# Softmax reciprocals of a two-layer transformer kernel: eight columns turned and spread by DMA, the second layer's norm low parts on VectorE, and a new order

## What was changed

1. The 128 x 8 reciprocals are turned as they are, in one transpose to 8 x 128. ScalarE copies that to `r_row`; one DMA writes it to device memory, and two more read each head's row of 512 back to 64 partitions of `r_sb`. The spread on GpSimd goes.
2. The low part of the norm (`norm_low`) stays on GpSimd in the first layer and goes to VectorE in the second.
3. All entries of the three tables are new numbers, so each engine runs its steps in another order; "rd" (the read back) is a new step, and "spread" is gone.

```diff
 PAIR_TIMES = {
     True: {
...
-        "max": (5.859, 6.455, 12.181, 14.856),
...
-        "recip": (21.036,),
-        "spread": (21.037,),
-        "r": (27.805,),
-        "rc": (27.51,),
...
-        "av": (23.301, 27.962),
-        "o": (34.093,),
...
+        "max": (6.281, 9.649, 14.853, 15.107),
...
+        "recip": (22.729,),
+        "r": (17.168,),
+        "rc": (16.634,),
...
+        "av": (17.625, 23.835),
+        "o": (32.844,),
+        "rd": (19.025,),
...
+            def spill_recips(g):
+                sp.wait_ge(S["r_made"], at("r_made", "rc", g))
+                sp.dma_start(r_s[g % 2].rearrange("h (t q) -> (h t) q", q=P), r_row[:, :]).then_inc(r_spilled, 16)
+
+            def spread_recips(g):
+
+                sp.wait_ge(r_spilled, 16 * (g + 1))
+                if g:
+                    sp.wait_ge(S["o_made"], at("o_made", "o", g - 1))
+                for head in range(2):
+                    sp.dma_start(r_sb[half(head), :], r_s[g % 2, head:head + 1, :].broadcast_to([DH, N])
+                                 ).then_inc(r_in, 16)
...
-            def spread(g):
...
-                pool.tensor_tensor(r_in[:, :, :, :].rearrange("p t h d -> p h t d"),
-                                   recips[:, :, :].unsqueeze(3).broadcast_to(shape4),
-                                   ones[:, 0:1].unsqueeze(2).unsqueeze(3).broadcast_to(shape4),
-                                   ALU.mult).then_inc(S["r_in_made"], 1)
...
             def recip_rows(g):
 
-                pe.wait_ge(S["r_in_made"], at("r_in_made", "spread", g))
+                pe.wait_ge(S["recip_made"], at("recip_made", "recip", g))
                 claim("r", g)
-                for t in range(QT):
-                    ins = pe.transpose(pj("r", g)[:, t * P:(t + 1) * P],
-                                       r_in[:, t, :, :].rearrange("p h d -> p (h d)"), ident[:, :])
-                ins.then_inc(S["pj_full"], 1)
+                pe.transpose(pj("r", g)[0:2 * QT, 0:P], recips[:, :, :].rearrange("p h t -> p (h t)"), ident[:, :]
+                             ).then_inc(S["pj_full"], 1)
...
                 if g:
-                    act.wait_ge(S["o_made"], at("o_made", "o", g - 1))
-                act.copy(r_sb[:, :], pj("r", g)).then_inc(S["r_made"], 1)
+                    act.wait_ge(r_spilled, 16 * g)
+                act.copy(r_row[:, :], pj("r", g)[0:2 * QT, 0:P]).then_inc(S["r_made"], 1)
...
+            def norm_low(u, n):
+
+                f, hi, lo = (h_f, h_hi, h_lo) if n == 0 else (h2_f, h2_hi, h2_lo)
+                dve.wait_ge(S["h_hi_made"], at("h_hi_made", "high", u, n))
+                dve.tensor_tensor(lo[:, :], f[:, :], hi[:, :].bitcast(F32), ALU.subtract).then_inc(S["hlo_dve"], 1)
...
                 dve.wait_ge(S["av_done"], at("av_done", "av", g, KT - 1))
-                dve.wait_ge(S["r_made"], at("r_made", "rc", g))
+                dve.wait_ge(r_in, 16 * 2 * (g + 1))
```

More of the change, by code:

```diff
@@ L92 @@
     True: {
[L93 to L101, removed]
-        "max": (5.859, 6.455, 12.181, 14.856),
-        "exp": (2.732, 2.755, 2.76, 2.888, 10.554, 10.834, 12.021, 12.69),
-        "recip": (21.036,),
-        "spread": (21.037,),
-        "r": (27.805,),
-        "rc": (27.51,),
-        "t": (18.285, 18.847, 19.601, 20.042, 20.219, 20.337, 22.986, 24.863),
@@ L109 @@
-        "tc": (17.01, 17.445, 17.503, 19.383, 19.523, 19.599, 22.646, 25.908),
-        "av": (23.301, 27.962),
-        "o": (34.093,),
+        "q": (-29.315,),
+        "rot_q": (-19.441,),
+        "hi_q": (-18.121,),
+        "lo_q": (-10.217,),
+        "k": (-17.046,),
+        "rot_k": (-7.831,),
+        "hi_k": (-10.826,),
+        "lo_k": (-2.569,),
+        "sm": (-3.662, 6.781),
+        "max": (6.281, 9.649, 14.853, 15.107),
+        "exp": (-0.584, 0.912, 2.294, 3.7, 6.476, 7.389, 7.604, 7.94),
@@ L112 @@
+        "recip": (22.729,),
+        "r": (17.168,),
+        "rc": (16.634,),
+        "t": (14.03, 14.869, 15.431, 15.619, 15.685, 17.712, 19.179, 21.782),
+        "tc": (13.534, 14.621, 14.716, 15.278, 15.618, 18.709, 18.965, 21.419),
+        "av": (17.625, 23.835),
+        "o": (32.844,),
+        "rd": (19.025,),
     },
     False: {
[L114 to L130, removed]
+        "q": (-11.7,),
@@ new lines @@
+        "hi_q": (-11.946,),
+        "lo_q": (-1.632,),
+        "k": (-13.844,),
+        "hi_k": (-14.643,),
+        "lo_k": (-2.567,),
+        "sm": (-2.263, 4.618),
+        "max": (8.036, 8.941, 14.229, 14.453),
+        "exp": (0.575, 0.906, 1.23, 1.269, 4.812, 5.641, 6.884, 8.776),
+        "recip": (17.2,),
+        "r": (15.617,),
+        "rc": (13.736,),
+        "t": (12.993, 15.726, 15.762, 15.866, 16.132, 16.577, 18.256, 19.377),
+        "tc": (13.173, 14.077, 14.351, 14.639, 15.921, 16.424, 17.858, 19.126),
@@ L131 @@
+        "av": (18.274, 25.078),
+        "o": (32.947,),
+        "rd": (18.542,),
     },
@@ L134 @@
     True: {
[L135 to L178, removed]
+        "norm0": (-34.43,),
+        "root0": (-34.156, -33.507, -31.692, -29.331),
+        "normalise0": (-28.117,),
+        "turn0": (-34.258,),
+        "shift0": (-25.221,),
@@ new lines @@
+        "high0": (-34.995,),
+        "low0": (-26.631,),
+        "v": (-8.84, 8.618, 13.095, 15.831, 15.894, 20.584, 29.088, 80.836),
+        "bias0": (18.081,),
+        "out": (145.154, 145.499, 147.712, 148.202),
+        "res0": (154.786,),
+        "norm1": (155.142,),
+        "root1": (155.607, 155.776, 156.019, 156.314),
+        "normalise1": (157.06,),
+        "bias1": (181.782,),
+        "turn1": (152.172,),
+        "shift1": (160.765,),
+        "high1": (152.105,),
+        "low1": (161.767,),
@@ new lines @@
+        "load": (124.909,),
+        "cq": (154.634, 157.309, 164.186, 164.688, 175.353, 189.6, 199.199, 200.188),
+        "rot_cq": (163.797, 163.924, 172.798, 173.13, 187.201, 198.337, 204.328, 204.344),
+        "cs": (162.566, 179.176, 196.323, 206.352),
+        "turn_c": (169.195, 187.994, 203.458, 215.318),
+        "cmax": (174.807, 192.572, 204.095, 215.612),
+        "csub": (175.48, 197.395, 203.07, 213.105),
+        "cexp": (173.269, 194.298, 204.269, 209.113),
+        "csum": (188.176, 206.672, 213.943, 218.819),
@@ new lines @@
+        "cnorm": (189.486, 207.133, 209.597, 213.988),
+        "turn_p": (198.077, 214.833, 215.622, 219.209),
+        "cout": (210.859, 211.306, 212.682, 214.429),
+        "res1": (222.209,),
+        "norm2": (222.228,),
+        "root2": (223.242, 227.665, 227.944, 227.966),
+        "normalise2": (230.541,),
+        "bias2": (230.328,),
+        "turn2": (224.649,),
+        "shift2": (233.853,),
+        "high2": (225.471,),
+        "low2": (232.503,),
+        "gate": (229.086, 231.21, 232.485, 235.308),
@@ L179 @@
+        "gelu": (230.612, 232.356, 232.951, 234.704),
+        "fout": (240.753, 241.851, 243.723, 245.404),
+        "res2": (253.345,),
     },
     False: {
[L181 to L223, removed]
+        "norm0": (-30.881,),
+        "root0": (-28.084, -24.27, -23.492, -22.372),
@@ new lines @@
+        "normalise0": (-21.595,),
+        "turn0": (-24.207,),
+        "shift0": (-15.66,),
+        "high0": (-21.622,),
+        "low0": (-12.011,),
+        "v": (-9.357, -8.95, 6.987, 13.409, 60.508, 67.404, 68.275, 78.08),
+        "bias0": (75.269,),
+        "out": (149.762, 149.888, 150.079, 150.121),
+        "res0": (154.1,),
+        "norm1": (156.799,),
+        "root1": (158.312, 158.903, 160.091, 161.823),
+        "normalise1": (163.3,),
+        "bias1": (169.367,),
+        "turn1": (163.407,),
@@ new lines @@
+        "shift1": (170.764,),
+        "high1": (163.694,),
+        "low1": (172.944,),
+        "cs": (169.205, 170.745, 176.987, 187.517),
+        "turn_c": (178.12, 180.706, 187.151, 199.882),
+        "cmax": (178.581, 182.682, 191.079, 200.155),
+        "csub": (97.362, 157.141, 159.113, 173.885),
+        "cexp": (170.862, 182.674, 188.145, 189.038),
+        "csum": (183.583, 189.288, 200.319, 201.606),
+        "cnorm": (100.464, 158.009, 176.526, 192.779),
+        "turn_p": (185.809, 197.932, 201.809, 202.778),
@@ new lines @@
+        "cout": (195.326, 195.872, 196.624, 198.625),
+        "res1": (203.931,),
+        "norm2": (205.733,),
+        "root2": (205.752, 211.968, 213.629, 214.297),
+        "normalise2": (216.221,),
+        "bias2": (217.98,),
+        "turn2": (207.288,),
+        "shift2": (217.344,),
+        "high2": (207.832,),
+        "low2": (218.661,),
+        "gate": (216.048, 216.157, 229.054, 237.879),
+        "gelu": (215.546, 216.259, 233.164, 237.436),
+        "up": (221.74, 222.027, 235.255, 238.071),
@@ L224 @@
+        "hid": (234.31, 234.532, 238.717, 246.166),
+        "fout": (242.505, 242.736, 243.531, 244.59),
+        "res2": (253.827,),
     },
@@ L226 @@
 ONCE_TIMES = {
-    ("ada", 0): (-335.872,),
-    ("vecs", 0): (-120.396,),
+    ("ada", 0): (-292.82,),
+    ("vecs", 0): (-222.343,),
```

(101 more changed lines are left out.)

## What the kernel has to compute

```python
q = heads(h @ wq); k = heads(h @ wk); v = heads(h @ wv)     # h: the modulated norm of x
sim = einsum('bhnd,bhmd->bhnm', q, k) * DH ** (-0.5)         # 512 x 512 for each head
a = softmax(sim, axis=-1)
o = einsum('bhnm,bhmd->bhnd', a, v)
x = o.reshape(b, n, 1024) @ wo + bo + x
```

## Baseline

| | us |
|---|---|
| median of 3 runs | 1220.19 (1219.75 to 1222.17) |
| the profiled execution's own time | 1224.35 |
| its span in the profile | 1222.5 |
| TensorE matmuls busy | 1146.7 (94%) |
| VectorE busy | 806.7 (66%) |
| ScalarE busy | 844.1 (69%) |
| GpSimd busy | 524.0 (43%) |
| mean granted clock of TensorE | 0.978 |

### One profiled run, no edit

The page is one execution under the profiler, slowest core; times in us unless marked ns, Lnnn a source line. Parts: engine busy times, 40 slices in busy tenths (PEclk is TensorE's granted clock), DMA queues, the critical chain, the costliest instruction groups (busy, mean ns, idle before and its releaser), DMA issues.

```text
span 1222.5 us, 20282 instructions
## 1 busy us (share of the span) xinstructions
PE 1146.7 (94%) x7102; PEld 761.7 (62%) x7102; DVE 806.7 (66%) x1595; ACT 844.1 (69%) x1949; POOL 524.0 (43%) x444
## 2 busy tenths in 40 slices
PE   4799999999999999999999999999999999999955
PEld 3566666566665566555676675776676666766644
DVE  4555767788578874888657875577547764685343
ACT  2487785667766686676866778679768777679601
POOL 1755565985669756796405611131002300131021
PEclk9699999999999999999999999999999999999977
DMA  6212101000000000000010230000000000000000
GB/s 190 78 40 80 42 1 53 1 1 9 2 9 1 1 10 1 10 1 18 10 45 9 36 72 25 1 1 9 10 1 1 10 3 8 1 1 1 9 1 9
DMA packets 37316, 24.80 MB, mean 20 GB/s; under 512 B 18656, under 2 KB 31328, under 8 KB 37216
## 3 DMA queue, kind: packets, MB, share of 16 engines
q1 hardware_dynamic: 36640, 22.45, 6.7%
q10 hardware_dynamic: 576, 1.05, 0.3%
HBM read 17.20 MB, written 6.29 MB: 19 GB/s over the span
## 4 chain that ended last, share of the span: by engine, by line
PE 72%; DVE 9%; POOL 9%; ACT 5%; issue 3%; DMA 1%; SPq 0%; DVEq 0%; POOLq 0%; ACTq 0%
PE o_bank L1014 15%; PE pj_bank L989 15%; PE s_pair L978 13%; PE pj_bank L857 6%; PE pj_bank L1026 5%; PE pj_bank L859 4%; PE pj_bank L858 4%; POOL rot_b L767 3%; DVE h_f L1407 3%; PE pj_bank L1076 2%; PE pj_bank L1060 2%; PE pj_bank L998 2%; ACT arena L1217 2%; POOL rot_a L769 2%; POOL cqT L769 1%
## 5 line engine op out<-in xcount | busy, mean ns | idle before, releaser
L1227 ACT COPY arena<-pj_bank 128x512 f32<-128x512 f32 x512 | 277.3, 607 | 176.0 <-PE pj_bank L989 175.8
L1217 ACT ACTIVATE arena<-s_pair,negmax 128x512 f32<-128x512 f32 x512 | 349.4, 713 | 4.3 <-DVE negmax L1452 3.4
L1452 DVE TENSOR_REDUCE negmax<-s_pair 128x2 f32<-128x1024 f32 x256 | 303.7, 1211 | 50.5 <-PE s_pair L978 49.6
L989 PE MATMUL pj_bank<-ident,arena 128*128 128x128 f32 x2048 | 274.0, 278 | 2.7 <-DVE x_new L1521 2.4
L989 PEld LDWEIGHTS pj_bank<-ident,arena 128*128 128x128 f32 x2048 | 225.2, 141 | 66.1 <-issue 33.3
L1014 PE MATMUL o_bank<-arena,v_sb 128*64 128x512 f32 x1024 | 249.5, 605 | 2.0 <-ACT arena L1227 2.0
L767 POOL TENSOR_TENSOR rot_b<-rot_b,rope_cs 128x512 f32<-128x512 f32 x96 | 125.0, 1302 | 139.6 <-DVE rot_b L1440 139.6
L789 POOL TENSOR_TENSOR r_in<-recips,ones 128x512 f32<-128x512 f32 x64 | 67.0, 1047 | 271.4 <-DVE recips L1460 271.4
L1014 PEld LDWEIGHTS o_bank<-arena,v_sb 128*64 128x64 f32 x1024 | 61.2, 135 | 103.6 <-issue 76.1
L978 PE MATMUL s_pair<-k_hi,q_hi 64*128 64x512 f32 x512 | 118.0, 451 | 6.3 <-POOL k_lo L798 5.3
L1217 ACT ACTIVATION_READ_ACCUMULATOR arena<-s_pair,negmax 128x1 f32 x512 | 117.6, 230 | 0.0
(11 more groups left out here) (172 smaller groups left out, 1832.0 us busy)
## 6 DMA issues: line engine op xcount, KB each, us to landing
stage<-w SPq DMA_DIRECT2D x11, 256.0 KB, 3.0
vw_s<-x_new SPq DMA_DIRECT2D x8, 256.0 KB, 2.4
vw<-vw_s SPq DMA_DIRECT2D x32, 64.0 KB, 2.2
arena<-w ACTq DMA_DIRECT2D x4, 256.0 KB, 4.7
x_sb<-x SPq DMA_DIRECT2D x4, 256.0 KB, 2.9
cqT<-w SPq DMA_DIRECT2D x2, 512.0 KB, 8.6
wo<-w SPq DMA_DIRECT2D x2, 512.0 KB, 7.7
kw_s<-h_hi SPq DMA_DIRECT2D x4, 256.0 KB, 2.6
```

The costliest lines, as they stand in the source:

```text
L989: ins = pe.transpose(pj("t", g, i)[:, t * P:(t + 1) * P], probs[:, g % 2, t, head, kt * P:(kt + 1) * P], ident[:, :])
L1217: act.activation(probs[:, g % 2, t, head, :], scores("sm", g, t)[:, head, :], ACT.Exp, bias=negmax[:, g % 2, t, head:head + 1], accum_out= ...
L1227: act.copy(probsT[:, i // 2, i % 2, :], pj("t", g, i)).then_inc(S["pt_made"], 1)
L1452: dve.tensor_reduce(negmax[:, g % 2, t, :], scores("sm", g, t)[:, :, :], AX_X, ALU.max, negate=True).then_inc(S["max_made"], 1)
```

## Forecast, written ahead of the run

The prediction took TensorE to bound the kernel, busy 429.33 of 430 us between 700 and 1130 us. It summed 1220.2 - 21.1 (transposes) - 2 (first layer) = 1197 us, transfers hidden, with a range of 1185 to 1211.

## Measured

Faster: a run takes 2.7% less time than it did.

The changed kernel takes 1187.53 us (median of 4 runs, 1185.10 to 1189.54) against 1220.32 us: a ratio of 0.9728 with a 95% interval of 0.9707 to 0.9749, 32.8 us faster. The profiled execution took 1189.54 us, with a span of 1187.7 us.

The account below looks back on a forecast made before the run.

Parts of the forecast that it names:

- The direction: Whole kernel: faster than 1220.2 us, chance 0.84, against 0.05 for the same and 0.11 for slower.
- the first term: TensorE's queue: three of four reciprocal transposes leave each of 64 pairs, 0.33 us a pair, saving 21.1 us.
- the second term: First layer's middle: GpSimd's lost work lets TensorE, idle 18.4 us there, gain 2 us, an estimate.
- two transfers in a row: Between turned reciprocals and division: some 2.2 us each, about 5 us with issue, expected hidden in a 15 us period.
- The strongest way to the other side: SyncE's queue: late transfers delay the division, TensorE waits 0.6 us more per pair; +17 us, 1237 us; slower had chance 0.11.
- the rest of the order: Kernel's start and end: the rest of the new order moves them by an unknown few us.

## Looking back

### Why the prediction was right, and where its sum was off

The prediction was 1197 us in a range of 1185 to 1211; the kernel takes 1187.5 us against 1220.3. The direction and the first term were right; the second term, 2 us for what leaves GpSimd, was five to ten times too small. The time lay 2.5 us inside the lower end of the range: that it lay inside is owed to the width of the range, and not to the second term.

**The cause of the gain.** Two loads left two engines, in an order that can use it. With three idle transposes put back into TensorE's queue in each of the 64 pairs, the changed kernel was 17.2 us slower. With GpSimd's spread of 1.04 us put back in the first layer's 32 pairs, it was 20.4 us slower where the spread waits for the reciprocals, and 10.0 where it does not. The two loads together make 27 to 38 us, and the gain is 33.2 by the ratio (sums of separate runs, each difference good to about 3 us; both loads together were not put back). Which of the two prices the spread of the kernel before had is not shown: between 150 and 560 us GpSimd never stood idle ahead of a spread there, and 58.0 us ahead of those put back, which stand at another place in its queue. The old code in the new order, with such waits as well, took 1.0081 of the time before: the order by itself gained nothing. But it is a condition: the changed code in the old order took 1366.5 us, and 1229.4 us with only the turn of the reciprocals moved forward.

**Step: three transposes leave TensorE, 64 x 0.33 = 21.1 us.** Right in kind, a little too large: 17.2 us were measured, 0.27 for a pair. The price for TensorE's queue was not what was off: put back, three transposes held the chain for 0.33 us in a first-layer pair and 0.39 in a second-layer one. In a second-layer unit of 8 pairs 2.9 of these 3.1 us became time. In a first-layer unit only 1.9 of 2.6 did, and TensorE's idle time fell by 0.5: there TensorE's queue is not all that sets the time.

**Step: 2 us for the first layer, where GpSimd loses its spreads.** This is the term that was mis-sized. The prediction saw 18.4 us of TensorE idle in 410 us of the first layer and credited 2 of them, where GpSimd was busy for only 296 of the 410. Put back, the spread cost 10.0 us with no wait for the reciprocals and 20.4 with it: a wait at the head of a queue holds up all that stands behind it. Two readings failed. A busy share of 72% is no sign of slack in a queue whose work comes in a chain: in the first layer queries and keys pass through GpSimd twice (the rotation, and the low part behind ScalarE's high part) before TensorE may use them. And idle TensorE was not the full measure: a first-layer unit fell from 147.2 to 139.0 us, while TensorE's idle time in it fell by only 3.9 (6.3 to 2.4); its busy time fell by the other 4.3. The three transposes, put back, returned 2.4 of these, and the spread, put back, 1.7 with no matmul more: the ends of matmuls are modelled in the records, and a busy TensorE can be one that is held up.

The chain of waits of the kernel before named GpSimd in that unit; its shares by line, 339.65 to 486.89 us:

```profile
by line: PE o_bank L1014 12.9%; PE pj_bank L989 9.2%; PE s_pair L978 8.7%; POOL rot_b L767 8.5%; DVE h_f L1407 5.5%; PE pj_bank L857 5.1%; PE pj_bank L1026 5.0%; POOL rot_a L769 4.4%; POOL cqT L769 4.0%; PE pj_bank L859 3.3%; PE pj_bank L85
```

Three rotation steps on GpSimd make 16.9%, 25 us of the unit. After, in the same unit, the listed lines are TensorE's but for the first of VectorE:

```profile
by line: PE pj_bank L999 20.6%; PE s_pair L988 19.0%; PE o_bank L1022 18.8%; PE pj_bank L867 7.9%; PE pj_bank L868 5.9%; PE pj_bank L869 5.9%; PE pj_bank L1034 5.3%; PE pj_bank L1084 2.9%; PE pj_bank L1068 2.7%; PE pj_bank L1048 2.6%; DVE h
```

**Step: two transfers in a row, about 5 us, are hidden by the new order.** Right. The division waited for them once, for 1.1 us. The strongest way to the other side, transfers that arrive late and hold up the division and TensorE for +17 us, was also the right one to name, and its price too small: with the code in the old order the division waited 189.4 us for transfers and the kernel took 143 us more. By the Trainium skill ("DMA: Bandwidth & Descriptors", Anatomy of one DMA), a transfer on the GpSimd path has a fixed cost of about 2 us whatever its size. The transfers here go out from SyncE: the read back took longer, 2.9 us to landing for 128 KB in the median, and the 4 KB write less, as it had landed 1.2 us after its issue began (406.59 to 407.80 us).

**Step: the rest of the order moves the start and the end by a few unknown us.** The stretch up to the first unit's sum changed by +0.2 us and the end by +0.8. The second layer's norm low parts, now 0.70 us on VectorE instead of 1.27 on GpSimd in the chain at the end, brought no shorter end: 52.1 us before, 52.9 after. They were not tried alone. The stretch in which the second layer begins became 0.4 us longer, though its 8 pairs lost their transposes too (put back, these cost 2.6 us there).

**What stays open.** Which moves of the new order, beside the early turn, the first layer needs; what the spread cost in the kernel before (10.0 and 20.4 us are prices at another place in the queue); and what the second layer's norm low parts, the spreads that left the second layer and ScalarE's shorter copy gave, as none of these was put back alone.

### What to carry to other kernels

Price what leaves a second engine by the chain of waits, not by that engine's busy share: an engine that is 72% busy can set the pace if other engines' work passes through its queue in order, and an operation that waits at the head of that queue costs its wait as well as its time. A round trip through device memory was a good bargain here for a small rearrangement, once the order left it the 5 us that it takes; before taking one, find the step that needs the data and put the producer that far ahead. When a change moves work and order together, test both halves: here neither alone was faster than before, and only both together were.

### What the runs showed of the hardware

The 4 KB write of 8 partitions to device memory held SyncE's queue for only 1.2 us from its issue to the issue of the read behind it, where the reads of 2 KB to 64 partitions each took 2.9 us to land, in the median. A lone transpose of 128 x 8 held TensorE's chain for 0.11 us behind a projection and for 0.20 behind score matmuls; with three of 128 x 128 put ahead of it, the four held 0.44 and 0.59 at these places. Behind the three it held 0.11, like a full one, so its thin side saved nothing there. In the unit of the first layer in which late transfers left TensorE idle for 25.8 of 174 us, the mean granted clock was 0.94, so a part of the unit ran at the lower of the clock's two levels; in the same unit of all other runs the mean was 1.00, but for one (0.99).
